# Latent attention over eight sequences: one unrolled pass turned into a hardware loop of two passes of four

**Profiler page.** One profiled execution on the slowest core, in us unless ns is written; L12 is line 12 of the kernel. 1 busy time (PEld: TensorE's weight loads), 2 busy tenths in 40 slices (PEclk: granted clock), 3 DMA queues, 4 the chain that ended last, 5 costly groups with the idle time before them and its releaser, 6 DMA issues. The chain is left out here.

```text
span 6130.9 us, 133480 instructions
## 1 busy us (share of the span) xinstructions
PE 5180.2 (84%) x49616; PEld 2644.8 (43%) x49616; DVE 3348.0 (55%) x6454; ACT 3737.5 (61%) x10637; POOL 2080.7 (34%) x1681
## 2 busy tenths in 40 slices
PE   7997999899988998899988998899986059999982
PEld 3223444344443444344443444344443034555562
DVE  5334666466645665466645665466645954444432
ACT  3786777378755887377855877378851035555520
POOL 0112444045423544044513444144410034443303
PEclk8998999899989999899989999899986579899996
DMA  0002333133322333133312333133310010000045
GB/s 20 1 1 88 111 104 101 44 105 111 109 64 76 111 107 90 54 110 101 114 54 81 106 107 90 54 110 107 109 53 1 0 34 2 2 2 1 1 131 48
DMA packets 264629, 416.27 MB, mean 68 GB/s; under 512 B 43602, under 2 KB 86121, under 8 KB 262016
## 3 DMA queue, kind: packets, MB, share of 16 engines
q1 hardware_dynamic: 259152, 399.82, 21.4%
q0 software_dynamic: 4784, 7.45, 1.4%
HBM read 53.12 MB, written 11.53 MB: 11 GB/s over the span
## 5 line engine op out<-in xcount | busy, mean ns | idle before, releaser
L825 ACT ACTIVATE pr<-banks,nm,rnl 128x96 f32<-128x96 f32 x3072 | 1273.8, 443 | 9.4 <-DVE nm L668 2.9
L734 POOL TENSOR_TENSOR pr<-pr,ri 128x768 f32<-128x768 f32 x384 | 564.2, 1469 | 1618.5 <-DVE ri L675 1540.6
L867 PE MATMUL banks<-xs,wqkv 128*128 128x512 f32 x1536 | 884.9, 672 | 111.7 <-POOL xs L728 72.1
L663 DVE TENSOR_REDUCE banks<-banks 128x8 f32<-128x768 f32 x384 | 371.2, 967 | 687.8 <-PE banks L934 687.0
L825 ACT ACTIVATION_READ_ACCUMULATOR pr<-banks,nm,rnl 128x1 f32 x3072 | 667.0, 217 | 0.0
L618 DVE TENSOR_TENSOR t<-banks,rot 128x512 f32<-128x512 f32 x768 | 520.1, 677 | 137.4 <-ACT sqs L796 137.4
L744 POOL TENSOR_TENSOR xq<-xcsd,t 128x512 f32<-128x512 f32 x384 | 489.1, 1274 | 160.3 <-DMA t<-t 158.8
L966 PEld LDWEIGHTS banks<-pt,vb 96*64 96x64 f32 x12288 | 406.2, 142 | 304.5 <-DVE pt L681 224.1
L622 DVE TENSOR_TENSOR xcsd<-banks,rot 128x512 f32<-128x512 f32 x768 | 520.6, 678 | 0.0
L966 PE MATMUL banks<-pt,vb 96*64 96x64 f32 x12288 | 460.5, 230 | 65.9 <-DVE pt L681 65.9
L809 ACT ACTIVATE vst<-banks 128x512 f32<-128x512 f32 x384 | 229.2, 597 | 470.0 <-PE banks L877 459.3
(11 more groups left out here) (289 smaller groups left out, 8533.9 us busy)
## 6 DMA issues: line engine op xcount, KB each, us to landing
t<-t SPq DMA_DIRECT2D x1536, 128.0 KB, 2.1
vb<-vst SPq DMA_DIRECT2D x192, 384.0 KB, 4.3
vb<-vst SPq DMA_DIRECT2D x192, 256.0 KB, 3.6
vb<-vst SPq DMA_DIRECT2D x96, 128.0 KB, 5.0
wqkv<-p_Wqkv SPq DMA_DIRECT2D x7, 1536.0 KB, 9.2
wup<-p_wup SPq DMA_DIRECT2D x16, 512.0 KB, 4.4
rot<-c_rot SPq DMA_DIRECT2D x7, 1024.0 KB, 7.3
vb<-vst SPq DMA_DIRECT2D x96, 64.0 KB, 3.8
```

Source lines behind the costliest of these rows:

```text
L663: dve.tensor_reduce(maxima.rearrange("p (l a) -> p l a", a=2), scored.rearrange("p a (l k) -> p l a k", k=KB), AX.X, ALU.max, negate=True)\
L734: pool.tensor_tensor(probs, probs, m.ri[:, i % 2, :].unsqueeze(2).to_broadcast([P, 2 * PH, KB]), ALU.mult).then_inc(s["norm"], 1)
L825: last = act.activation(m.pr[:, i % 2, pl, a, :], s_ps[:, a, pl * KB:(pl + 1) * KB], ACT.Exp, bias=m.nm[:, i % 2, 2 * pl + a:2 * pl + a + ...
L867: pe.matmul(ring(g, n), m.wqkv[:, col:col + P], m.xs[:, g // 2 % 2, :], start=True, stop=True)\
```

**Old kernel.**

| | before |
|---|---|
| time, median of 3 | 6132.77 us (6127.57 to 6133.18) |
| profiled execution: time, span | 6132.77 us, 6130.9 us |
| mean granted TensorE clock | 0.903 |
| busy TensorE, VectorE, ScalarE, GpSimd | 84%, 55%, 61%, 34% |
| stage of latent attention | from 4962 to 5855 us of the span |
| stage `combine` | from 6025 us to the end |

**Computes.**

```python
# latent attention, for each of the 8 sequences (T = 512, 16 heads of 64, causal)
latent_kv = x @ w_kv_down                 # 128 -> 128
kv = latent_kv @ w_kv_up                  # 128 -> 2 * 1024
q = x @ w_q                               # 128 -> 1024
att = softmax(causal(q k^T / 8))
x_attn = (att v) @ w_out
# experts: 4096 tokens, the 2 best of 32 experts each, 160 places per expert
xe = xf[idx]                              # rows of tokens gathered by expert
out = zeros.at[idx].add(w * expert(xe))   # and added back, weighted
```

**Patch.**

`latent_attention` now covers four sequences (`LR = 4`) and stands in a hardware loop that runs it twice, with its closing clears and barrier inside the loop. The first sequence of each pass starts without a prefetch. The 32 sends of a pass no longer stand between the normalisings: GpSimd issues them one behind the other at the start of the pass, before its first normalising, from copies of the token rows (`xrb`) and of the slot numbers (`slotb`) that VectorE makes right after it has copied the first sequence's input. In `combine` the ring of gather buffers goes from 16 to 4.

```diff
--- before.py
+++ after.py
@@ -34,6 +34,7 @@
 
 H1, HD1 = 16, 64
 R1 = 128
+LR = 4
 HDT = H1 * HD1
 
 
@@ -1167,7 +1168,7 @@
             rotary_tables(dve, m).then_inc(s["rot"], 1)
 
 
-def latent_attention(nc, m, d):
+def latent_attention(nc, m, d, b):
 
 
 
@@ -1181,12 +1182,12 @@
     LAST, HP = VAL + 1, P // 2
     V0 = HDT
     with stage(nc, "lat", "xin", "lat", "latc", "v", "vev", "q", "qev", "k", "kev", "score", "nm", "exp", "ri", "norm",
-               "turn", "pta", "ptd", "pv", "atev", "wo", "out", "sent") as (block, s):
+               "turn", "pta", "ptd", "pv", "atev", "wo", "out", "ids", "sent") as (block, s):
         a_ps, b_ps, v_ps, lat_ps = m.ps[0:2], m.ps[2:4], m.ps[4:6], m.ps[6]
         s_ps, pt_ps, pv_ps, o_ps = m.ps2[0:2], m.ps[4:6], m.ps[6:8], m.ps[7]
 
         def here(r):
-            return slice(r * T, (r + 1) * T)
+            return bass.ds((b * LR + r) * T, T)
 
         def keys_of(n):
             return (items[n % NI][0] + 1) * P
@@ -1195,9 +1196,9 @@
             return half.rearrange("p (a c) -> p a c", a=2)[:, :, 0:keys_of(n) // 2]
 
         def steps():
-            for r in range(B):
+            for r in range(LR):
                 for i in range(NI + LAST):
-                    yield r, i, r * NI + i, (i - NI if r + 1 < B and NI <= i < NI + NP_ // 2 else None)
+                    yield r, i, r * NI + i, (i - NI if r + 1 < LR and NI <= i < NI + NP_ // 2 else None)
 
         @block.gpsimd
         def _(pool):
@@ -1207,19 +1208,15 @@
                 pool.tensor_tensor(probs, probs, m.ri[:, n % RING, :].unsqueeze(2).to_broadcast([P, 2, keys_of(n)]),
                                    ALU.mult).then_inc(s["norm"], 1)
 
-            def send(k):
-                t, j = divmod(k, 2)
-                pool.indirect_dma_start(d["s_in"], bass.IndirectOffsetOnAxis(ap=m.slotu[:, j, t:t + 1], axis=0),
-                                        m.xr[:, t, :], None,
-                                        bounds_check=SLOTS - 1, oob_is_err=False).then_inc(s["sent"], 16)
-
-            sends = 0
-            for n in range(B * NI):
+            pool.wait_ge(s["ids"], 1)
+            for t in range(LR * KT):
+                for j in range(2):
+                    pool.indirect_dma_start(d["s_in"], bass.IndirectOffsetOnAxis(ap=m.slotb[:, j, t:t + 1], axis=0),
+                                            m.xrb[:, t, :], None,
+                                            bounds_check=SLOTS - 1, oob_is_err=False).then_inc(s["sent"], 16)
+            for n in range(LR * NI):
                 normed(n)
-                if n % NI >= NI // 2 and sends < 2 * B * KT:
-                    send(sends)
-                    sends += 1
-            pool.wait_ge(s["sent"], 16 * 2 * B * KT)
+            pool.wait_ge(s["sent"], 16 * 2 * LR * KT)
             pool.dma_reset()
 
         @block.vector
@@ -1253,6 +1250,8 @@
                 dve.tensor_copy(turned(m.pt[:, n % 2, 1, :], n), turned(pt_ps[1], n)).then_inc(s["ptd"], 1)
 
             stream(0)
+            dve.tensor_copy(m.xrb, m.xr[:, bass.ds(b * LR * KT, LR * KT), :])
+            dve.tensor_copy(m.slotb, m.slotu[:, :, bass.ds(b * LR * KT, LR * KT)]).then_inc(s["ids"], 1)
             for u in range(NP_):
                 key(u)
             for r, i, n, j in steps():
@@ -1262,7 +1261,7 @@
                     row_sums(n - 1)
                 if TURN <= i < NI + TURN:
                     probs_t(n - TURN)
-                if i == NI // 2 and r + 1 < B:
+                if i == NI // 2 and r + 1 < LR:
                     stream(r + 1)
                 if j is not None:
                     key(NP_ * (r + 1) + 2 * j)
@@ -1435,7 +1434,7 @@
                         query(u)
                         key(u)
                 if i == NI + LAST - 1:
-                    if r + 1 < B:
+                    if r + 1 < LR:
                         for u in range(NP_):
                             value(NP_ * (r + 1) + u)
                     pe.wait_ge(s["atev"], NG * (r + 1))
@@ -1827,9 +1826,9 @@
 
 def combine(nc, m, d):
 
-    RING = 16
-    with stage(nc, "comb", *[f"got{i}" for i in range(RING)], "acc", "out") as (block, s):
-        got = [s[f"got{i}"] for i in range(RING)]
+    with stage(nc, "comb", "got0", "got1", "got2", "got3", "acc", "out") as (block, s):
+        got = [s["got0"], s["got1"], s["got2"], s["got3"]]
+        RING = len(got)
 
         @block.gpsimd
         def _(pool):
@@ -2024,6 +2023,8 @@
                 route(nc, m, d)
         with ExitStack() as scope:
             m.zrow = sb(scope, "zrow", [P, D])
+            m.xrb = sb(scope, "xrb", [P, LR * KT, D])
+            m.slotb = sb(scope, "slotb", [P, 2, LR * KT], U32)
             m.w_kvd = sb(scope, "w_kvd", [P, R1])
             m.w_kvu = sb(scope, "w_kvu", [P, 2 * HDT])
             m.w_q1 = sb(scope, "w_q1", [P, HDT])
@@ -2040,7 +2041,8 @@
             m.pt = sb(scope, "pt", [P, 2, 2, T])
             m.attnT = sb(scope, "attnT", [P, H1 // 2, T])
             load_latent(nc, m, d)
-            latent_attention(nc, m, d)
+            with nc.Fori(0, B // LR) as b:
+                latent_attention(nc, m, d, b)
 
         m.xo = sb(ctx, "xo", [P, NT, D])
         token_rows(nc, m, m.xsum, m.xo, "orows")
@@ -2054,7 +2056,7 @@
             m.hm = sb(scope, "hm", [P, 2, 3, CAP])
             m.sg = sb(scope, "sg", [P, 2, CAP])
             m.ye = sb(scope, "ye", [P, 2, 2, 2, D])
-            m.yt = sb(scope, "yt", [P, 16, 2, D])
+            m.yt = sb(scope, "yt", [P, 4, 2, D])
             with nc.Fori(0, GRP // GU) as i:
                 experts(nc, m, d, i)
             combine(nc, m, d)
```

**Effect.** The kernel now needs 0.74% more time.

The changed kernel takes 6189.59 us (median of 8 runs, 6157.09 to 6203.39). Beside the kernel before in the same comparison (6133.72 us) the ratio is 1.0074 with a 95% interval of 1.005 to 1.0096, so 45 us slower (31 to 59). The two medians lie further apart, 55.9 us; 13 executions of the changed kernel are on record in all (6155.53 to 6203.39 us), and the ratio of the means over them is 1.0075. A second comparison of the same two kernels gave 1.0081 (1.0054 to 1.0107).

A forecast was written before the change was run, and what follows sets the result against it. TensorE, about 93% busy in the latent attention, was taken to set the pace. Burst 28, loop edge 9, clock 4 and ring 1 sum to 42 us; 6132.8 + 42 = 6175 us, range 6152 to 6196 us.

The forecast's parts named there:

- The burst: Start of each latent attention pass: 32 sends at 1.25 us take about 40 us, stalling TensorE, 2 x 14 = 28 us.
- way to no slowdown: Sends issue much faster, hiding under 28 us of projections, and the granted clock stays higher: about 6140 us; 0.04 within 0.2%.
- The loop edge: Edge of the loop around latent attention and the loop's exit: 9 us, the lost prefetch costing little more.
- The clock: Matmuls at the lower clock level behind three TensorE pauses of 8 to 15 us: 4 us in all.
- The ring: Gathers in `combine`: 4 buffers still cover a round trip, as transfers and not issuing set the end; about 1 us.
- The sum: Whole kernel: 28 + 9 + 4 + 1 = 42 us slower, 6175 us; chance of slower 0.93.

**Why the prediction was right, and which term was too small.**

The main cause is shown. The 32 indirect sends that now stand ahead of the first normalising of each pass keep GpSimd busy until 43 us after the input copy, 15 us past the 28 us that the projections need, and TensorE stands 14.9 and 14.4 us waiting for it. With the sends put back between the normalisings, and everything else as changed, the slowdown fell from 0.74% to 0.14% (interval -0.07% to 0.35%). With one such burst put into the kernel before, that kernel became 0.23% slower (0.06 to 0.39%). The burst accounts for some 27 us of the loss; the loop around the stage and a longer time of the same matmuls make up the rest.

Over two traces of either kernel, the stage of latent attention grew by 49.6 us, from a mean of 894.0 to 943.7. TensorE stood 35.5 us longer (59.7 to 95.2), and the same matmuls took 14.2 us longer (834.3 to 848.5).

- **The burst.** The prediction said that the sends of a pass would be issued 1.25 us apart, end near 43 us, and cost 2 x 14 = 28 us of standing. They came 1.28 us apart and ended at 43.2 us, and the standing of TensorE in the stage fell from 95.2 us to 68.6 with the sends put back, so the burst holds 26.6 us. Right in mechanism and size. The run times moved by more, 0.60% or 37 us, and in the one trace with the sends put back the matmuls were 11.5 us shorter too (837.0 against 848.5). The prediction's way to no slowdown, that a burst might be issued fast enough to hide under the projections, did not happen with 32 sends; with 16 ahead of each pass it did, and TensorE stood no longer than with none.
- **The loop edge.** It was put at 9 us together with the loop's exit, mostly from the gap at the edge of another loop in the same kernel. With the sends put back, the loop left 68.6 - 59.7 = 8.9 us of extra standing, of which the bare gap between the passes is 6 to 7 us. Right, by one trace of that version; with half of the sends ahead of each pass it was 6.9 us.
- **The clock.** The prediction allowed 4 us for matmuls at the lower level behind pauses of TensorE. The matmuls took 14.2 us longer: this is the term of the sum that was too small, and the reason given for it explains little of them. The first sequence of a pass held 131.7 to 134.3 us of matmuls in four passes with the burst, and 131.4 and 130.5 in two with the sends put back, so the stall of 14 us added about 1.5 us a pass. What grew is the number of sequences with a slow stretch, some 20 us of work at the granted clock of 0.50: 4 and 5 of eight before, 6 and 6 with the change, at 8.9 us of matmul time each; as an estimate from these, 1.5 x 8.9 = 13 us. When the stall was filled with 15 matmuls a pass, so that TensorE hardly stood, the lower clock came in the first pass all the same, and the stage stayed at 944.3 us. By the Trainium skill (TensorE: Matmul & The Clock Gate, section "HAM oscillation — how this bites in real kernels") the clock falls across waits of TensorE, which would have made the filled version faster; the measurement decides against it as the cause of the slow stretch in that first pass.
- **The ring.** The prediction allowed 1 us for 4 gather buffers instead of 16, since transfers and not issuing end that stage. From the end of latent attention to the end of the kernel it is 276.3 to 276.8 us in the three traces with 16 buffers and 276.3 to 277.8 in the five with 4. The means, 276.5 and 277.3 us, are 0.7 us apart, which is within that scatter: a cost of 1 us is neither shown nor excluded.
- **The sum.** 42 us were forecast and 45 (31 to 59) measured, with 50 (33 to 66) in the second comparison; the measured median of 6189.59 us lies 15 us above the forecast and inside the range. Over two traces of either kernel the parts of the stage are 26.6 us for the burst, 8.9 for the loop and 14.2 for the matmuls, 49.7 in all. The two large terms were right, and the clock was short by about 10 us. The total came close in spite of it, as the other terms erred by at most 1.4 us.

Open: which part of the change brings the additional slow stretches. The busy time of the same matmuls follows the granted clock of the stage: 822.8 us at 0.95 (one burst in the unrolled kernel), 831.8 at 0.94 and 836.8 at 0.93 (the kernel before), 837.0 at 0.93 (the sends put back), 843.7 at 0.92 (half a burst), 847.9 and 849.1 at 0.90 (the changed kernel). Most are single traces, and the first is of the fastest of ten executions. Half a burst, without any stall, had 6 slow sequences as the changed kernel has, and the sends put back had 5. So the stall is not needed for them. Whether the second start of the stage brings them, or the sends ahead of it, was not tested apart.

**What to carry to other kernels.**

Work that is free between the links of a chain is not free in front of its first link. Before collecting small operations of a side engine into a burst, multiply their spacing by their number and compare with the time until that engine is first needed: here 32 x 1.28 = 41 us against 28 us, where 16 sends would have been hidden. A hardware loop around a pipelined stage costs its edge, about 9 us of standing here, for each extra pass. For a change worth under 1%, take a second trace of the unchanged kernel before an odd stretch is explained by the change.

**What was not expected of the hardware.**

TensorE's granted clock fell to its lower level, 1.2 GHz, while TensorE was busy and with no long pause before. In the kernel before it happened 30 us after the latent attention begins in one trace, where TensorE had stood for only 2.0 of the 28.3 us up to the first normalising and then worked through 22 us at 0.50 without a break, and it did not happen in the other trace. It moved the first sequence between 133.0 and 140.4 us, and the program is the same both times. With the sends put back, and again with half a burst, it happened in both passes (first sequences of 138.6 to 139.9 us). Later in the stage a sequence of 107.2 us takes about 114.6 us when it holds one such stretch. Single executions of the kernel before lay between 6110.57 and 6158.83 us in one comparison; that the places of these stretches make this scatter is likely, but was not tested.
